# Output projection of two heads packed in 128 rows, bias part on another engine, and two changes of order, in an attention and expert kernel

### What does this kernel compute?

```python
xn = _layernorm(x)
# attention
q, k = (xn @ w_q) / sqrt(64), (xn @ w_k) / sqrt(64)        # 16 heads of 64
v = xn @ w_v
att = softmax(where(causal, q @ k.T, -inf))
attn = (att @ v).reshape(bs, n, 16 * 64) @ w_u + b_u
# experts
x2 = _layernorm(xn) * gamma + beta
scores, idx = top_k(softmax(x2 @ Wr + br), 2)
full_e = relu(x2 @ W1_e + b1_e) @ W2_e + b2_e
c = einsum('ef,efh->eh', relu(b1), W2) + b2
ffn = xn + sum_k scores_k * (full[idx_k] - c[idx_k] + c.sum(axis=0))
out = x + attn + ffn
```

### What was edited?

For pairs 0 to 6, GpSimd first adds the two halves of a head's value product, and puts the 64 rows of both heads of a pair in one tile of 128 rows; this is split in high and low and goes through three matmuls instead of four. The last pair has its own weights `w_last`. The bias part of pair 0 is written straight to `csum` by GpSimd, of pairs 1 to 5 it is made by VectorE in step 6, of pairs 6 and 7 as before. The scale of the scores moves from the weights (GpSimd) into the row maximum operation. On VectorE `head_recip` comes ahead of `row_max`. In pairs 0 and 1 the values come ahead of the hidden block in step 2.

```diff
-        wu_raw, wu_1, wu_2 = sb("wu_raw", [P, 2, P]), sb("wu_1", [P, 2, P], F32R), sb("wu_2", [P, 2, P], F32R)
+        wu_raw, wu_hi, wu_lo = sb("wu_raw", [P, P]), sb("wu_hi", [P, P], F32R), sb("wu_lo", [P, P], F32R)
+        wu_last = sb("wu_last", [P, 2, P])
...
+        LATE_BIAS = PAIRS - 2
...
-                    hidden[1:2] + ([("v", v)] if more_v else []),
+                    [("v", v)] + hidden[1:2] if it < 2 else hidden[1:2] + ([("v", v)] if more_v else []),
...
-                nc.gpsimd.tensor_scalar(wqk_raw[:, 0, :], wqk_raw[:, 0, :], QK_SCALE, 1.0, ALU.mult, ALU.mult
-                                        ).then_inc(wqk_scaled, 1)
-                pool.wait_ge(wqk_scaled, pair + 1)
...
-                nc.gpsimd.tensor_scalar(wu_1[:, :, :], wu_raw[:, :, :], 1.0, 1.0, ALU.mult, ALU.mult).then_inc(wu_hi_done, 1)
+                nc.gpsimd.tensor_scalar(wu_hi[:, :], wu_raw[:, :], 1.0, 1.0, ALU.mult, ALU.mult).then_inc(wu_hi_done, 1)
                 pool.wait_ge(wu_hi_done, pair + 1)
-                rows = slice(HD, P)
-                nc.gpsimd.tensor_scalar(wu_2[0:HD, :, :], wu_raw[0:HD, :, :], 1.0, 1.0, ALU.mult, ALU.mult
+                nc.gpsimd.tensor_tensor(wu_lo[:, :], wu_raw[:, :], wu_hi[:, :].bitcast(F32), ALU.subtract
                                         ).then_inc(wu_lo_done, 1)
-                nc.gpsimd.tensor_tensor(wu_2[rows, :, :], wu_raw[rows, :, :], wu_1[rows, :, :].bitcast(F32), ALU.subtract
-                                        ).then_inc(wu_lo_done, 1)
...
+            def first_bias_part():
+                for f in range(FB):
+                    nc.gpsimd.tensor_scalar(csum[:, f, :], w2_raw[:, P * f:P * (f + 1)], rb1[:, f:f + 1], 1.0, ALU.mult, ALU.mult
+                                            ).then_inc(c_added, 1)
...
-            def split_head(head):
+            def sum_head(head):
+
                 pool.wait_ge(o_norm, head + 1)
                 if head >= 2:
-                    pool.wait_ge(out_ready, head // 2)
-                nc.gpsimd.tensor_scalar(o_1[:, head % 2, :], o_n[:, :], 1.0, 1.0, ALU.mult, ALU.mult).then_inc(o_hi, 1)
-                pool.wait_ge(o_hi, head + 1)
-                nc.gpsimd.tensor_scalar(o_2[HD:P, head % 2, :], o_n[0:HD, :], 1.0, 1.0, ALU.mult, ALU.mult).then_inc(o_dup, 1)
-                pool.wait_ge(o_dup, head + 1)
-                nc.gpsimd.tensor_tensor(o_2[0:HD, head % 2, :], o_n[0:HD, :], o_1[0:HD, head % 2, :].bitcast(F32), ALU.subtract
-                                        ).then_inc(o_lo, 1)
+                    pool.wait_ge(op_lo_done, head // 2)
...
+                h = slice(HD * (head % 2), HD * (head % 2 + 1))
+                nc.gpsimd.tensor_scalar(o_low[:, :], o_n[HD:P, :], 1.0, 1.0, ALU.mult, ALU.mult).then_inc(o_moved, 1)
+                pool.wait_ge(o_moved, head + 1)
+                nc.gpsimd.tensor_tensor(o_pair[h, :], o_n[0:HD, :], o_low[:, :], ALU.add).then_inc(o_sum, 1)
+                pool.wait_ge(o_sum, head + 1)
+
+            def split_pair(pair):
+                pool.wait_ge(o_sum, 2 * (pair + 1))
+                if pair:
+                    pool.wait_ge(out_ready, pair)
+                nc.gpsimd.tensor_scalar(op_hi[:, :], o_pair[:, :], 1.0, 1.0, ALU.mult, ALU.mult).then_inc(op_hi_done, 1)
+                pool.wait_ge(op_hi_done, pair + 1)
+                nc.gpsimd.tensor_tensor(op_lo[:, :], o_pair[:, :], op_hi[:, :].bitcast(F32), ALU.subtract).then_inc(op_lo_done, 1)
...
-                    split_head(2 * it - 1)
-                add_bias_part(it)
+                    sum_head(2 * it - 1)
+                    split_pair(it - 1)
+                if it == 0:
+                    first_bias_part()
+                if it >= LATE_BIAS:
+                    late_bias_part(it)
...
-                nc.vector.tensor_tensor_reduce(prb[slot_of(unit)][:, :], score_view(unit), mask[:, NK - n:NK], 1.0, MASKED,
+                nc.vector.tensor_tensor_reduce(prb[slot_of(unit)][:, :], score_view(unit), mask[:, NK - n:NK], QK_SCALE, -MASKED,
                                                ALU.add, ALU.min, nmax[:, m]).then_inc(max_done, 1)
...
+            def add_bias_part(e):
+                dve.wait_ge(ld_w2, 16 * (e + 1))
+                dve.wait_ge(c_added, FB * e)
+                for f in range(FB):
+                    nc.vector.scalar_tensor_tensor(out=csum[:, f, :], in0=w2_raw[:, P * f:P * (f + 1)],
+                                                   scalar=rb1[:, FB * e + f:FB * e + f + 1], in1=csum[:, f, :],
+                                                   op0=ALU.mult, op1=ALU.add).then_inc(c_added, 1)
...
+                    if unit % QB == 1:
+                        head_recip(unit // QB)
                     if unit + AHEAD < UNITS:
                         row_max(unit + AHEAD)
-                    if unit % QB == 1:
-                        head_recip(unit // QB)
...
+                    if u == 6 and 0 < it < LATE_BIAS:
+                        add_bias_part(it)
...
-                for h in range(2):
-                    pe.matmul(ps[:, ring_bank("out", pair), :], wu_1[:, h, :], o_1[:, h, :], start=(h == 0), stop=False)
-                    mm = pe.matmul(ps[:, ring_bank("out", pair), :], wu_2[:, h, :], o_2[:, h, :], start=False, stop=(h == 1))
-                mm.then_inc(out_ready, 1)
+                three(ps[:, ring_bank("out", pair), :], wu_hi[:, :], wu_lo[:, :], op_hi[:, :], op_lo[:, :], True, True
+                      ).then_inc(out_ready, 1)
```

More of the change, by code:

```diff
@@ L25 @@
 LN_EPS = 1e-5
-MASKED = 3.0e38
+MASKED = -3.0e38
 TINY = float(np.finfo(np.float32).tiny)
@@ L34, with build @@
 PARAMS = BR + NX
-def build(nc, x, later, params, w_qk, w_v, w_u, w_1, w_2, out):
+def build(nc, x, later, params, w_qk, w_v, w_u, w_last, w_1, w_2, out):
     KB = x.shape[0]
@@ L97, in build @@
         o_n = sb("o_n", [P, NQ])
-        o_1 = sb("o_1", [P, 2, NQ], F32R)
-        o_2 = sb("o_2", [P, 2, NQ], F32R)
+        o_pair, o_low = sb("o_pair", [P, NQ]), sb("o_low", [HD, NQ])
+        op_hi, op_lo = sb("op_hi", [P, NQ], F32R), sb("op_lo", [P, NQ], F32R)
         h_st = sb("h_st", [P, 2, NQ])
@@ L142, in build @@
         ld_g = [sem("ld_g_even"), sem("ld_g_odd")]
-        wqk_scaled, wqk_hi_done, wqk_lo_done = sem("wqk_scaled"), sem("wqk_hi_done"), sem("wqk_lo_done")
+        wqk_hi_done, wqk_lo_done = sem("wqk_hi_done"), sem("wqk_lo_done")
         wv_hi_done, wv_lo_done, wu_hi_done, wu_lo_done = (
@@ L153, in build @@
         t_ready, t_hi, t_lo = sem("t_ready"), sem("t_hi"), sem("t_lo")
-        o_ready, o_norm, o_hi, o_lo, o_dup, out_ready = (
-            sem("o_ready"), sem("o_norm"), sem("o_hi"), sem("o_lo"), sem("o_dup"), sem("out_ready"))
+        o_ready, o_norm, o_sum, op_hi_done, op_lo_done, out_ready = (
+            sem("o_ready"), sem("o_norm"), sem("o_sum"), sem("op_hi_done"), sem("op_lo_done"), sem("out_ready"))
+        ld_last, o_moved = sem("ld_last"), sem("o_moved")
         h_ready, h_relu, h_hi, h_lo = sem("h_ready"), sem("h_relu"), sem("h_hi"), sem("h_lo")
@@ L186, in build @@
         WARM, WARM_BETWEEN, WARM_AGAIN = 20, 3, 2
-        MADE_FIRST, MADE = 6, 7
+        MADE_FIRST, MADE = 6, 6
         HALVES = (slice(0, 2 * P), slice(2 * P, NQ))
@@ L274, in spread_done @@
             return 64 * (pair + 1) - (16 if h == 0 else 0)
-        def wu_split(pair):
-            return 2 * pair + 2
         def head_bank(head):
@@ L318, in load_wu @@
                 if pair:
-                    sp.wait_ge(wu_lo_done, wu_split(pair - 1))
-                sp.dma_start(wu_raw[:, :, :], w_u[pair]).then_inc(ld_wu, 16)
+                    sp.wait_ge(wu_lo_done, pair)
+                sp.dma_start(wu_raw[:, :], w_u[pair]).then_inc(ld_wu, 16)
             def load_w1(e):
@@ L329, in load_w2 @@
                     sp.wait_ge(w2_lo_done, e)
-                    sp.wait_ge(c_added, e)
+                    sp.wait_ge(c_added, FB * e)
                 sp.dma_start(w2_raw[:, :], w_2[e]).then_inc(ld_w2, 16)
@@ L381, in _ @@
                     spread(it + 1, 0)
-                if it:
+                if it and nxt:
                     load_wu(it)
+                if it == 1:
+                    sp.dma_start(wu_last[:, :, :], w_last).then_inc(ld_last, 16)
                 if nxt:
@@ L408, in _ @@
         def _(pool):
-            nc.gpsimd.memset(o_1[:, 0, :].bitcast(F32), 1.0).then_inc(warm_made, 1)
+            nc.gpsimd.memset(op_hi[:, :].bitcast(F32), 1.0).then_inc(warm_made, 1)
             nc.gpsimd.memset(mask[:, 0:NK - 2 * P], 0.0).then_inc(made, 1)
@@ L448, in split_wu @@
                     pool.wait_ge(out_ready, pair)
-                nc.gpsimd.tensor_scalar(wu_1[:, :, :], wu_raw[:, :, :], 1.0, 1.0, ALU.mult, ALU.mult).then_inc(wu_hi_done, 1)
+                nc.gpsimd.tensor_scalar(wu_hi[:, :], wu_raw[:, :], 1.0, 1.0, ALU.mult, ALU.mult).then_inc(wu_hi_done, 1)
                 pool.wait_ge(wu_hi_done, pair + 1)
-                rows = slice(HD, P)
```

(65 more changed lines are left out.)

### What did one profiled run look like?

How to read it: one execution, slowest core, us unless ns; L and a number is a source line. 1 busy time by engine, 2 the same in 40 slices (tenths; PEclk the granted TensorE clock), 3 DMA queues, 4 the chain that set the end, 5 groups by cost and what they waited for, 6 DMA issues and landing times.

```text
span 227.1 us, 4090 instructions; the slowest of 8 cores (223.5 to 227.1 us)
## 1 busy us (share of the span) xinstructions
PE 212.8 (94%) x1249; PEld 180.9 (80%) x1249; DVE 183.0 (81%) x385; ACT 171.4 (75%) x359; POOL 171.2 (75%) x227
## 2 busy tenths in 40 slices
PE   7897989997999999799999999899999999999993
PEld 6585768877787898689897898789887898788893
DVE  1886799949886989959895979869895988898973
ACT  2585999756995799757986889858986889689621
POOL 6468597488885999799986999799977999645400
PEclk9999999999999999999999999999999999999999
DMA  4387065859528384775739282845547192870301
GB/s 132 104 175 174 2 134 123 167 93 240 130 67 175 130 161 122 162 116 114 191 86 202 85 187 93 163 119 132 145 114 190 46 197 84 176 197 0 95 0 46
DMA packets 17261, 28.78 MB, mean 127 GB/s; under 512 B 2296, under 2 KB 7128, under 8 KB 17240
## 3 DMA queue, kind: packets, MB, share of 16 engines
q1 hardware_dynamic: 14688, 24.44, 48.7%
q10 hardware_dynamic: 2552, 4.10, 5.9%
HBM read 14.05 MB, written 0.31 MB: 63 GB/s over the span
## 4 chain that ended last, share of the span: by engine, by line
PE 37%; POOL 16%; ACT 13%; DMA 13%; issue 8%; DVE 7%; SPq 3%; ACTq 1%; DVEq 0%; POOLq 0%
PE ps L976 6%; PE ps L1019 6%; PE ps L989 5%; DMA r_bc<-recip_rows 5%; PE ps L930 5%; PE ps L932 4%; PE ps L931 4%; DMA k_c<-k_hi 4%; ACT prb L609 4%; SPq L349 3%; ACT h_st L585 3%; ACT pT_hi L620 3%; DVE prb L767 2%; POOL k_lo L501 2%; ACT hid_hi L591 2%
## 5 line engine op out<-in xcount | busy, mean ns | idle before, releaser
L767 DVE CUSTOM_DVE_ANT_0 prb<-ps,mask 128x1024 f32<-128x1024 f32 (+1 forms) x64 | 52.2, 816 | 20.2 <-PE ps L976 19.8
L620 ACT ACTIVATE pT_hi<-ps 128x256 fp32r<-128x256 f32 (+1 forms) x96 | 47.6, 515 | 21.7 <-PE ps L989 21.6
L609 ACT ACTIVATE prb<-prb,nmax 128x1024 f32<-128x1024 f32 (+1 forms) x64 | 53.1, 830 | 12.1 <-DVE nmax L767 10.6
L778 DVE TENSOR_TENSOR pT_lo<-ps,pT_hi 128x256 fp32r<-128x256 f32 (+1 forms) x96 | 54.1, 592 | 6.0 <-ACT pT_hi L620 5.0
L989 PE MATMUL ps<-ident,prb 128*128 128x128 f32 x320 | 47.7, 273 | 1.2 <-DVE vv L759 1.1
L989 PEld LDWEIGHTS ps<-ident,prb 128*128 128x128 f32 x320 | 38.1, 141 | 7.5 <-DVE vv L759 1.6
L1019 PE MATMUL ps<-pT_hi,vv 128*128 128x512 f32 (+7 forms) x128 | 37.7, 314 | 0.6 <-DVE g_bc L793 0.6
L1019 PE MATMUL ps<-pT_lo,vv 128*128 128x512 f32 (+7 forms) x128 | 35.5, 314 | 0.0
L976 PE MATMUL ps<-k_hi,q_zd 128*128 128x256 f32 (+1 forms) x96 | 29.9, 366 | 1.3 <-issue 0.8
L753 DVE SCALAR_TENSOR_TENSOR hid_lo<-h_st,rb,hid_hi 128x512 fp32r<-128x512 f32 x32 | 29.2, 919 | 0.0
L976 PE MATMUL ps<-k_c,q_zd 128*128 128x256 f32 (+1 forms) x96 | 29.0, 356 | 0.0
(11 more groups left out here) (142 smaller groups left out, 469.6 us busy)
## 6 DMA issues: line engine op xcount, KB each, us to landing
w_raw<-w SPq DMA_DIRECT2D x16, 256.0 KB, 4.5
q_zd<-q_hi SPq DMA_DIRECT2D x15, 256.0 KB, 3.2
k_c<-k_lo SPq DMA_DIRECT2D x15, 256.0 KB, 3.9
k_c<-k_hi SPq DMA_DIRECT2D x15, 256.0 KB, 4.5
r_bc<-recip_rows ACTq DMA_DIRECT2D x15, 256.0 KB, 3.3
g_bc<-gate_rows SPq DMA_DIRECT2D x9, 256.0 KB, 5.8
q_zd<-q_lo SPq DMA_DIRECT2D x16, 128.0 KB, 3.2
wqk_raw<-w_qk SPq DMA_DIRECT2D x8, 128.0 KB, 5.2
```

The source lines that it names most:

```text
L609: nc.scalar.activation(v, v, ACT.Exp, bias=nmax[:, m], scale=-1.0, accum_out=rsum[:, head % 4, slot:slot + 1]).then_inc(exp_done, 1)
L620: nc.scalar.activation(pT_view(pT_hi[head % 2], unit, c), chunk_view(unit, c), ACT.Copy).then_inc(t_hi, 1)
L767: nc.vector.tensor_tensor_reduce(prb[slot_of(unit)][:, :], score_view(unit), mask[:, NK - n:NK], 1.0, MASKED, ALU.add, ALU.min, nmax[:, m] ...
L778: nc.vector.tensor_tensor(pT_view(pT_lo[head % 2], unit, c), chunk_view(unit, c), pT_view(pT_hi[head % 2], unit, c).bitcast(F32), ALU.subt ...
```

### How fast was the old version?

| what | before |
|---|---|
| median of 3 runs | 228.59 us (228.56 to 230.03) |
| the profiled execution | 228.92 us |
| its span, slowest core | 227.1 us |
| spans of the 8 cores | 223.5 to 227.1 us |
| TensorE (PE) busy | 212.8 us, 94% |
| VectorE (DVE) busy | 183.0 us, 81% |
| ScalarE (ACT) busy | 171.4 us, 75% |
| GpSimd (POOL) busy | 171.2 us, 75% |
| matmuls | 1249 |

### What did the forecast say?

The prediction took TensorE to bound the kernel where the change acts. Its terms, -1.6 (matmuls) - 1.6 (q/k weight waits) - 0.6 (reciprocal) + 1.2 (bias on VectorE) = -2.6 us, gave 226.0 us, range 223.3 to 228.8.

### Did it help?

The edit cost 0.8% of the run time.

| | before | after the change |
|---|---|---|
| median of 12 runs | 229.37 us | 231.23 us |
| ratio, 95% interval | | 1.008 (1.0058 to 1.0102) |
| profiled execution | 228.92 us | 233.12 us |
| its span, slowest core | 227.1 us | 231.3 us (core 7) |
| spans of the 8 cores | 223.5 to 227.1 us | 226.2 to 231.3 us |

The kernel became 0.8% slower, some 1.9 us. In some executions the cores of one die run at a lower granted clock and the kernel takes longer; the ratios, and the medians given for the experiments, leave those executions out.

What follows compares the result with a forecast made beforehand.

Steps and rivals of the forecast that it cites:

- Only work taken from TensorE, or a wait of TensorE, is worth time.: Between 100 and 125 us TensorE is busy 24.76 of 25 us; once the pipeline is full, only its time counts.
- the 1.00 us from which the bias operations were priced: Time of a 512-column VectorE operation before the change; from it 1.2 us a pair was estimated for the bias.
- 1.6 us goes for certain: One of four 512-column matmuls goes from each of seven output projections, on the chain of waits: 7 x 0.23 us.
- about half a microsecond of work: What GpSimd was expected to gain in work for the new sums, against 3.1 us lost per pair for the bias.
- The waits for the q/k weights, -1.6 us: GpSimd's bias part stands ahead of the wqk split that TensorE awaits; of 2.3 us of waits about 1.6 should go.
- The reciprocal, -0.6 us: Moving the reciprocal earlier on VectorE touches a TensorE wait of 1.5 us; 0.6 us of it was expected back.
- The fear that it holds the row maximum back: The earlier reciprocal delays the widest row maximum while ScalarE finishes its exponential; TensorE could wait 0.5 us in every pair.
- The bias part on VectorE, 6 us of work and +1.2 us of time: Five pairs' bias on VectorE, mostly in free time; later pT_lo frees its bank later, for which 1.2 us was charged.
- The way to a slower kernel: Bias block and reciprocal on VectorE each make TensorE wait 0.5 us in every pair, taking all back: about 230 us.

### Why was the prediction wrong?

It forecast 226.0 us, a gain. Measured were 231.23 us against 229.37 us, a ratio of 1.008 (1.0058 to 1.0102).

**The main cause.** The sum had no term for the two engines blocking each other. After the change GpSimd's order of work lets its subtractions for the low parts of w1, w2 and the packed pair run just when VectorE wants hid_lo (the low part of the hidden block, an instruction with two SBUF inputs). hid_lo then stands until GpSimd's instruction ends or is nearly done, and takes 1.73 us instead of 0.74 us, and its 32 instances went from 27.0 to 29.2 us before to 32.4 to 40.4 us. In VectorE's order of work the row maximum and the transposed probabilities that TensorE waits for come behind hid_lo, and hid_lo's time on the chain of waits rose from 4.4 to 7.5 us on average over the cores. When GpSimd made the three low parts by fills that read no SBUF and lasted as long, the changed kernel came to a ratio of 0.9974 (0.9928 to 1.002): about 2.4 us back, more than the 1.9 us that the change had lost. With shorter fills it took 227.49 us (0.9918). The kernel with the bias part on VectorE but without packing had been 2.9 us below the changed kernel in the mean span of a core, and with the same fills in both the two were 0.3 us apart. A part of what the fills give is freed collisions that are not new: without packing they took 1.1 us off the same mean (224.8 to 223.7 us). With the packed pair's low part alone filled nothing came back (ratio 1.0113). That points to the collisions with the weight splits; freeing these alone was not tried.

**"Only work taken from TensorE, or a wait of TensorE, is worth time."** This was read from a TensorE that was busy 24.76 of 25 us, and it is the step that failed. It holds only as long as nobody else gets later. In the same stage TensorE is now busy 24.15 us and VectorE 23.27 us (20.71 us before), and most of VectorE's 4.3 us of free time has gone, in part to standing still. The sign was in the rows of before: the 1.00 us from which the bias operations were priced is a hid_lo that had been held up; alone it takes 0.74 us.

**Seven matmuls, "1.6 us goes for certain".** The matmuls are gone (1242 instead of 1249), the time is not. Packed and not packed, both with the bias part on VectorE and the low parts filled, stand at ratios of 0.9918 and 0.9883, which their intervals don't tell apart. What the matmuls are worth stays open. To have the rows packed, GpSimd must finish a sum of both halves and then a split of the whole pair before it comes to the q/k weights. That is 0.61 + 1.28 + 0.61 + 1.29 = 3.8 us of operations in place of 0.62 + 0.61 + 1.28 = 2.5 us. With the bias part left on GpSimd this longer chain is what TensorE meets: 5.1 to 9.1 us of waits for wqk_lo (the low part of the q/k weights) on the eight cores of two such kernels, 1.0 to 2.3 us before, and 234.93 us with the packing alone, 235.10 us with all but the bias part. At such waits TensorE's clock also falls to half for 3.4 us at a time: 45 of the 56 cores of these runs had a mean clock under 0.995, against 5 of 96 after the change and 1 of 120 before, and these stretches go with an estimated 2.6 to 3.0 us of a core's time. Nothing of this cost was in the sum, which counted the sums only as about half a microsecond of work.

**The waits for the q/k weights, -1.6 us.** The mechanism was right: with the bias part on VectorE they are gone on all eight cores. The size was too large: the bias part on VectorE alone gave 228.58 us, ratio 0.996 (0.9926 to 0.9995), some 0.9 us, and that is net of whatever the bias operations cost on VectorE.

**The reciprocal, -0.6 us.** TensorE's waits for it are gone, but the gain is not shown: with the old order back the kernel took 231.37 us instead of 231.23 us, and the intervals overlap. The fear that it holds the row maximum back did not come true.

**The bias part on VectorE, 6 us of work and +1.2 us of time.** The work was right (5.6 to 7.1 us). Whether the charge was is open: in the changed kernel none of these operations is on the chain of waits of any core, but without packing they stretched to 10.0 to 13.5 us and stand on it with 3.2 to 6.7 us on six cores. Even so that kernel was the only one that computes everything and was faster than the one before.

The way to a slower kernel was named (VectorE making TensorE wait, about 230 us) but with the wrong carriers: not the bias block or the reciprocal themselves, but an operation that the change doesn't touch.

**What stays open.** How the 1.3 us between the two kinds of fill divide between a shorter GpSimd chain and noise, what freeing the weight splits alone would give, and what the new order of values in two pairs does alone. Reciprocal and values together changed the packed kernel with its bias part on GpSimd by 0.2 us, inside the intervals.

### What carries over to other kernels?

- Before work is moved between GpSimd and VectorE, list the VectorE instructions with two SBUF inputs, and ask which of them stand ahead of what TensorE waits for. A row whose min is 0.74 us and whose median is 1.30 us, as hid_lo's on the slowest core, is a sign of such a meeting.
- A matmul saved by arranging data on another engine can be paid for in that engine's chain. Add up that chain from its trigger to what the next engine takes from it, not its busy share.
- Test a suspected collision by replacing the other engine's instruction with one of the same length that doesn't read, and look at the length in the trace before the result is believed.
- When a kernel has new waits of TensorE, read the granted clock of every core before the time is put down to the waits alone.

### What did the runs show of the hardware?

- Start order decides. With GpSimd 0.10 us ahead, hid_lo took 1.73 us and GpSimd 1.28 us; with hid_lo 0.18 us ahead, hid_lo took 0.74 us and GpSimd 1.72 us. The section "Who interferes with whom" of the Trainium skill, "SBUF — State Buffer", states this order rule too.
- The edge between the two outcomes is sharp. In the traces of all ten kernels hid_lo still stood (up to 1.87 us) when its record began up to 0.034 us before that of a GpSimd operation with two inputs, and ran in 0.74 us when it began 0.037 us or more before.
- A GpSimd fill running at the same time left hid_lo at 0.74 us. The same section of the Trainium skill says that a GpSimd instruction which only writes does not contend with such a VectorE instruction, and the trace agrees.
- TensorE's clock fell to half for 3.4 us at a time in the packed kernels with the bias part on GpSimd, 16 times in their two traces, each time at a wait of TensorE of 1.6 to 4.0 us. On one core TensorE was busy for 5.05 of the 7.7 us before the fall; on a core of the same execution with 6.55 us busy in the same stretch the clock stayed full.
- Small fills on GpSimd in a row are cheap: seven of four columns took 0.29 us together, 24 of one column 0.86 us.
